# Two scans of a step made one instruction in the chunks that begin a sequence

## The edit

In even chunks the scans of m = 0 and m = 1 are one scan over 1024 contiguous columns. So that no state passes from one block to the other, the first decay column of m = 1 is zero there: it is set by a memset at the start and once more after the last m = 1 scan of each odd chunk, behind a wait for that scan, and ScalarE leaves this column out in even chunks. The one scan waits for both decays and raises `scanned` by 2 at its end. Odd chunks keep three scans.

```diff
-                            nc.scalar.activation(decay(n, m), delta[:, s, m, :], ACT.Exp,
+                            first = 1 if s == 0 and m == 1 else 0
+                            nc.scalar.activation(decay(n, m)[:, first:CH], delta[:, s, m, first:CH], ACT.Exp,
                                                  scale=a_neg[:, m, n:n + 1]).then_inc(decay_ready, 1)
...
-                nc.vector.sem_inc(scanned, MT)
+                nc.vector.memset(decay_ps[:, 1, 0:1], 0.0).then_inc(scanned, MT)
...
                 def scan(c, n, m):
...
+                    done = nc.vector.tensor_tensor_scan(hst[:, n % 2, m, :], decay(n, m), dbu[:, n % 2, m, :], init,
+                                                        ALU.mult, ALU.add)
+                    if c % 2 == 1 and n == N - 1 and m == 1 and c + 1 < NCH:
+                        done.then_inc(last_scanned, 1)
+                        dve.wait_ge(last_scanned, c // 2 + 1)
+                        done = nc.vector.memset(decay_ps[:, 1, 0:1], 0.0)
+                    done.then_inc(scanned, 1)
+
+                def scan_two(c, n):
+
+                    q = c * N + n
+                    dve.wait_ge(decay_ready, q * MT + 2)
+                    nc.vector.tensor_tensor_scan(hst[:, n % 2, 0:2, :].rearrange("p m t -> p (m t)"),
+                                                 decay_ps[:, :, :].rearrange("p m t -> p (m t)"),
+                                                 dbu[:, n % 2, 0:2, :].rearrange("p m t -> p (m t)"), 0.0,
+                                                 ALU.mult, ALU.add).then_inc(scanned, 2)
...
-                        for m in range(MT - 1):
-                            scan(c, n, m)
+                        if s == 0:
+                            scan_two(c, n)
+                        else:
+                            for m in range(MT - 1):
+                                scan(c, n, m)
```

More of the change, by code:

```diff
@@ L325, in mamba_moe @@
             scanned = sem("scanned")
+            last_scanned = sem("last_scanned")
             last_saved = sem("last_saved")
@@ L1224, in scan @@
                 def scan(c, n, m):
-                    q, s = c * N + n, c % 2
+                    q = c * N + n
                     dve.wait_ge(decay_ready, q * MT + m + 1)
[L1227 to L1230, removed]
+                    init = 0.0 if c % 2 == 0 else h_last[:, m, n:n + 1]
+                    done = nc.vector.tensor_tensor_scan(hst[:, n % 2, m, :], decay(n, m), dbu[:, n % 2, m, :], init,
[6 more added lines that the diff above has]
+                def scan_two(c, n):
+                    q = c * N + n
+                    dve.wait_ge(decay_ready, q * MT + 2)
[3 more added lines that the diff above has]
+                                                 ALU.mult, ALU.add).then_inc(scanned, 2)
                 def spread_b(c, n):
```

## What the kernel has to compute

```python
def _selective_scan(u, delta, A, Bm, Cm, Dv):
    deltaA = jnp.exp(delta[..., None] * A)
    deltaB_u = delta[..., None] * Bm[:, :, None, :] * u[..., None]

    def step(h, t):
        dA_t, dBu_t, C_t = t
        h = dA_t * h + dBu_t
        y = jnp.einsum('bdn,bn->bd', h, C_t)
        return (h, y)
    h0 = jnp.zeros(u.shape[:1] + A.shape, u.dtype)
    _, ys = jax.lax.scan(step, h0, (deltaA.transpose(1, 0, 2, 3), deltaB_u.transpose(1, 0, 2, 3), Cm.transpose(1, 0, 2)))
    y = ys.transpose(1, 0, 2)
    return y + u * Dv
```

## Baseline

| what | value |
|---|---|
| median of 3 runs | 1299.79 us (1297.52 to 1301.88) |
| profiled execution | 1301.51 us, span 1299.7 us |
| busy over the span | PE 90%, DVE 65%, POOL 55%, ACT 51% |
| VectorE busy in the 65 us from 450, 515, 580 | 60.4, 61.5, 62.5 us |
| VectorE scans from `decay_ps`, initial 0 (even chunks) | x128, mean 1199 ns |
| VectorE scans from `decay_sb`, initial 0 (even chunks) | x64, mean 1225 ns |
| VectorE `dbu`, 128x1536 | x128, mean 1729 ns |
| ScalarE decay into `decay_ps`, 128x512 | x256, mean 683 ns |

### Its profile

The page is one execution under the profiler, slowest core; times in us unless marked ns, Lnnn a source line. Parts: engine busy times, 40 slices in busy tenths (PEclk is TensorE's granted clock), DMA queues, the critical chain, the costliest instruction groups (busy, mean ns, idle before and its releaser), DMA issues.

```text
span 1299.7 us, 15398 instructions
## 1 busy us (share of the span) xinstructions
PE 1170.3 (90%) x4646; PEld 677.2 (52%) x4646; DVE 842.5 (65%) x1281; ACT 666.7 (51%) x1112; POOL 712.9 (55%) x353
## 2 busy tenths in 40 slices
PE   9888899899899899899989986788899999999995
PEld 3233244434334345335334343344498988888895
DVE  5477899899989989989999989992101111111110
ACT  3636647656755846846756754342144344344341
POOL 6644646657757667767666757764223333333333
PEclk9688889899979989979979978978999999999998
DMA  2101311221221141141132141119677787677770
GB/s 65 47 16 49 82 48 34 73 76 59 72 81 51 46 103 65 49 104 58 55 84 78 40 107 58 58 51 190 165 175 170 174 191 172 173 176 175 177 173 2
DMA packets 99953, 124.15 MB, mean 96 GB/s; under 512 B 11122, under 2 KB 88386, under 8 KB 99904
## 3 DMA queue, kind: packets, MB, share of 16 engines
q1 hardware_dynamic: 81760, 99.00, 27.1%
q0 software_dynamic: 18144, 24.59, 9.9%
HBM read 93.67 MB, written 22.77 MB: 90 GB/s over the span
## 4 chain that ended last, share of the span: by engine, by line
PE 43%; issue 31%; POOL 16%; DVE 3%; DMA 3%; ACT 2%; POOLq 0%; DVEq 0%; ACTq 0%
PE hp L1591 13%; PE yp L1607 12%; POOL hc L473 11%; PE y_ps L929 3%; PE b_bc L800 3%; POOL lists L456 3%; DMA du<-sp_one 3%; PE tr L1573 2%; PE work L837 2%; PE work L845 2%; PE work L836 2%; DVE hst L1228 2%; DVE dbu L1243 1%; POOL post_rstd L203 1%; PE work L883 1%
## 5 line engine op out<-in xcount | busy, mean ns | idle before, releaser
L473 POOL TENSOR_TENSOR hc<-hst,c_bc 128x1536 f32<-128x1536 f32 x128 | 442.7, 3459 | 269.0 <-DVE hst L1228 264.7
L929 PE MATMUL y_ps<-hc,ident 128*128 128x512 f32 x768 | 392.2, 651 | 6.0 <-POOL hc L473 6.0
L1510 POOL DMA_INDIRECT out<-ys,token x80 | 123.4, 1542 | 247.4 <-DVE ys L1658 203.5
L929 PEld LDWEIGHTS y_ps<-hc,ident 128*128 128x128 f32 x768 | 153.1, 207 | 198.9 <-issue 188.3
L1658 DVE TENSOR_SCALAR ys<-yp,gate_c 128x192 f32<-128x192 f32 x80 | 29.7, 413 | 314.6 <-PE yp L1607 314.6
L1243 DVE TENSOR_TENSOR dbu<-du,b_bc 128x1536 f32<-128x1536 f32 x128 | 221.3, 1729 | 10.0 <-PE b_bc L915 5.6
L682 ACT ACTIVATE decay_ps<-delta,a_neg 128x512 f32<-128x512 f32 x256 | 169.6, 683 | 98.3 <-DVE hst L1228 97.8
L1591 PE MATMUL hp<-xp,w_sb 64*128 64x256 f32 x1440 | 166.2, 382 | 4.4 <-ACT xp L1533 4.4
L1547 ACT ACTIVATE hid<-hp 128x512 f32<-128x512 f32 x120 | 67.3, 595 | 191.0 <-PE hp L1591 191.0
L1228 DVE TENSOR_TENSOR_SCAN hst<-decay_ps,dbu 128x512 f32<-128x512 f32 x128 | 148.3, 1199 | 24.6 <-ACT decay_ps L682 24.4
L1607 PE MATMUL yp<-w_sb,hid 128*128 128x192 f32 x960 | 162.6, 326 | 0.0
(11 more groups left out here) (171 smaller groups left out, 1159.6 us busy)
## 6 DMA issues: line engine op xcount, KB each, us to landing
c_bc<-c_scratch SPq DMA_DIRECT2D x64, 512.0 KB, 3.7
w_sb<-w SPq DMA_DIRECT2D x40, 576.0 KB, 5.4
w_sb<-w SPq DMA_DIRECT2D x40, 288.0 KB, 4.0
xt<-lists SPq DMA_DIRECT2D x40, 197.0 KB, 4.6
w_sb<-w SPq DMA_DIRECT2D x40, 192.0 KB, 3.9
du<-sp_one POOLq DMA_DIRECT2D x7, 768.0 KB, 8.3
delta<-du POOLq DMA_DIRECT2D x7, 768.0 KB, 5.8
lists<-pad SPq DMA_DIRECT2D x8, 591.0 KB, 10.9
```

Source lines behind the costliest of these rows:

```text
L473: nc.gpsimd.tensor_tensor(hc[:, n % HS, :, :], hst[:, n % 2, :, :], c_bc[:, (n // CG) % 2, n % CG:n % CG + 1, :].broadcast_to([P, MT, CH]) ...
L929: mm = nc.tensor.matmul(y_ps[:, m, :], ident[:, :], hc[:, n % HS, m, :], start=False, stop=(n == N - 1))
L1510: nc.gpsimd.indirect_dma_start(out, bass.IndirectOffsetOnAxis(token[:, i, t:t + 1], 0), ys[:, i, t, :], None, bounds_check=TOK - 1, oob_is ...
```

## Expected

The prediction took VectorE to bound the scan stage. It set 7.7 us of loss against 3.8 of gain, expected part of the loss to go into other waits, and took +4 us: 1304.0 us, range 1298.5 to 1308.5 us.

## On the chip

Run time went up by 0.78%.

The changed kernel takes 1309.45 us (median of 4 runs, 1309.12 to 1310.81), the kernel before 1299.43 us (4 runs, 1297.52 to 1301.88) beside it: ratio 1.0078, 95% interval 1.0059 to 1.0097. It is slower by 10.0 us. The two profiled executions differ by 8.0 us (spans 1307.7 and 1299.7 us), and all of it arises in the scan stage: the last scan starts at 884.67 us and before at 876.77 us, so 423 us follow it in both.

What follows compares the result with a forecast made beforehand.

Steps and rivals of the forecast that it cites:

- the loss in the first chunk: Chunk 0: VectorE waited five times, 20.7 us in all; half were let grow by 0.6 us, some 1.8 us lost.
- VectorE bounds the stage: Scan stage: VectorE is busy 60 to 63 us of every 65, so changes to its even-chunk queue mostly reach the end.
- one scan in place of two saves some 0.06 us a step: Even chunks: one instruction start less saves some 0.06 us, in 64 steps 3.8 us.
- 0.16 us fixed less 0.08 us of overlap: Cost of a scan: 0.16 us fixed, of which 0.08 us overlap the next instruction, assuming a scan column costs twice a `dbu` column.
- the late return of the first buffer: Even chunks: ScalarE begins a step's decays after both scans, leaving the silu burst behind them about 0.3 us later.
- The three places where ScalarE is late: Chunks 2, 4 and 6: longer scan waits of 0.9, 0.5 and 0.6 us, about 1.8 us a chunk, so 5.4 us.
- part of the loss would go into other waits: Scan stage: part of the loss goes into VectorE's other waits, on TensorE and DMA; +4 us was taken.
- The memsets, 0.5 us: VectorE: the three memsets with their waits add 0.5 us.

## Looking back

### Why the prediction was wrong

The prediction was 1304.0 us with a range of 1298.5 to 1308.5 us; the kernel takes 1309.45 us. The direction and the mechanism were right, the size was not. The step that failed is the loss in the first chunk, forecast as 1.8 us.

**The main cause.** One long scan must have both decays before it starts, and ScalarE makes the second about 0.6 us after the first. Where ScalarE runs behind, VectorE, which bounds this stage, waits that much longer: its waits for these decays grew from 24.4 to 35.8 us over the kernel (of the 11.4 us some 1.2 are TensorE's, see chunk 0 below), and the kernel got 10.0 us slower. With two scans kept and nothing changed but that the first waits for both decays, the kernel took 1310.68 us against 1296.4 us (ratio 1.0093, interval 1.0061 to 1.0124), all of the loss. With the buffers returned together as well, and still two scans, it took 1310.27 us (ratio 1.0092).

**That VectorE bounds the stage, and that one scan in place of two saves some 0.06 us a step: right.** VectorE's last scan came 7.90 us later in the profile, and the kernel ended 8.0 us later. Start to start, two scans of 512 columns took 2.23 us and one of 1024 takes 2.18. Over 64 steps that is 3.2 us, where 3.8 were forecast. (The forecast's own terms, 0.16 us fixed less 0.08 us of overlap, give 0.08 us a step, and it took 0.06.) The Trainium skill, "VectorE: DVE Perf Modes", section "The TRN2 errata — SBUF-src ops pay a fixed extra latency per instruction", says that with sources in SBUF a latency falls on each instruction whatever its size, so that one large tile pays it once; the 0.05 us agrees with that in kind (of the scan's inputs here one lay in SBUF).

**That the late return of the first buffer, and so ScalarE's later start, matters less than the wait for the second decay: right.** With two scans kept and only the first buffer returned late, the kernel took 1298.69 us against 1296.4 (ratio 1.0019, interval 0.9991 to 1.0047).

**The three places where ScalarE is late in chunks 2, 4 and 6 (behind the silu, behind the softplus, and behind the DMA that corrects the softplus), 0.9, 0.5 and 0.6 us: right in kind and, in chunk 4, nearly in size.** Added up they are 2.0 us a chunk; the forecast went on with 1.8. In chunk 4 the silu burst's wait grew by 0.86 us (0.38 to 1.24), the one behind the softplus by 0.64 (from none), that at the DMA correction by 0.61 (1.15 to 1.76), and one of 0.18 us came at the last step. Chunk 2 ran otherwise: its third wait vanished, because TensorE ran at the low one of its two levels earlier in the chunk and VectorE had already waited 2.50 us for TensorE; the waits for decays grew by 0.35 us only. In chunk 6 they grew by 0.61 us at the silu burst and by 0.67, 0.55 and 0.53 us at steps 8, 10 and 11 of its 16 (counted from 0), where none had been. Over chunks 2, 4 and 6 that is 5.0 us where 5.4 were forecast (summed from the timelines): that the total is so near is partly luck.

**Chunk 0, a loss of 1.8 us: this is the step that failed.** The forecast let half of five waits grow by 0.6 us (that is 1.5 us; it put 1.8). In fact all five grew and two came new, from 20.7 to 27.1 us in all, and the kernel lost 4.8 us in this chunk: it entered it 0.67 us ahead and left it 4.1 us behind. Three things make up the growth of 6.4 us.

First, the second decay: 0.6 us at each of steps 1 and 2, 0.54 at step 8, a new wait of 0.54 us at step 11, and 0.3 in smaller ones. This is the forecast's mechanism and its size for one wait, at more places.

Second, TensorE, about 1.2 us. The wait of step 1 grew by 1.56 us, and 0.95 of that came before it: the two matmuls whose result ScalarE evacuates ahead of the decays took longer. The kernel before, then the changed one:

```profile
68.39 1.12 PE L837 MATMUL work<-xn_b,w_in_b 64*128 64x512 f32 x2
```
```profile
67.71 2.07 PE L839 MATMUL work<-xn_b,w_in_b 64*128 64x512 f32 x2
```

The granted clock from 69 to 72 us was 0.96 in the first and 0.50 in the second, and six matmuls behind them took 4.62 us and not 4.39, which step 2's growth of 0.83 us has in it. It is not shown that the change caused this. In the kernel that only waits for both decays the matmuls started at 68.37 us, 0.02 us from the kernel before, with no wait grown until then, and took 2.07 us all the same; with only the late return of the buffer they took 1.13 us.

Third, step 14, where the wait grew not by 0.6 but by 2.6 us, because a loss that had gone into another wait came back. Before the change, VectorE, GpSimd and ScalarE there:

```profile
153.94 1.75 DVE L1243 TENSOR_TENSOR dbu<-du,b_bc 128x1536 f32<-128x1536 f32 x1 [1.81 <-PE b_bc L915]
...
160.26 2.34 DVE L1228 TENSOR_TENSOR_SCAN hst<-decay_ps,dbu 128x512 f32<-128x512 f32 x2 [3.43 <-ACT decay_ps L682]
```
```profile
148.35 0.99 POOL L426 DMA_DIRECT2D du<-sp_one  x1
```
```profile
156.64 1.48 ACT L644 ACTIVATE sp_one<-sp_one 128x1536 f32<-128x1536 f32 x1 [5.94 <-DMA du<-sp_one]
```

and after it, in the same order:

```profile
154.50 1.73 DVE L1258 TENSOR_TENSOR dbu<-du,b_bc 128x1536 f32<-128x1536 f32 x1
...
163.43 2.29 DVE L1242 TENSOR_TENSOR_SCAN hst<-decay_ps,dbu 128x1024 f32<-128x1024 f32 x1 [6.07 <-ACT decay_ps L684]
```
```profile
150.90 0.99 POOL L427 DMA_DIRECT2D du<-sp_one  x1
```
```profile
159.20 1.48 ACT L645 ACTIVATE sp_one<-sp_one 128x1536 f32<-128x1536 f32 x1 [7.60 <-DMA du<-sp_one]
```

At step 13 the changed kernel seemed to have won nearly all back: `dbu` starts 0.56 us later than before, as the 1.81 us of waiting for TensorE are gone. But GpSimd had issued the softplus DMA, which stands in its queue behind step 11's product, 2.55 us later (150.90 and not 148.35 us), and ScalarE's decays of step 14 stand behind that DMA (156.64 before, 159.20 now). So the scan of step 14 starts 3.17 us later. The forecast said that part of the loss would go into other waits (its 4 us are its 7.7 less 3.8, so it took nothing off for that); here such a wait hid it for one step only.

**The memsets, 0.5 us: right.** VectorE stands still for 0.07 us between the end of the two scans (278.76) and the memset behind them. From the pair's start to `dbu` it takes 2.57 us, where a pair without a memset takes 2.35 (476.71 to 479.06 in the timeline before), so 0.22 us three times, 0.7 us:

```profile
276.33 2.43 DVE L1230 TENSOR_TENSOR_SCAN hst<-decay_ps,h_last,dbu 128x512 f32<-128x512 f32 x2
278.83 0.06 DVE L1235 MEMSET decay_ps<- 128x1 f32 x1
278.90 1.75 DVE L1258 TENSOR_TENSOR dbu<-du,b_bc 128x1536 f32<-128x1536 f32 x1
```

**The sum.** 11.4 us more waiting for decays in even chunks and 0.7 us for memsets, less 3.2 us for the long scans, is 8.9 us. The profiled executions differ by 8.0; with the 0.67 us by which the changed one was ahead before the first scan it is 8.7, so all other waits together shrank by about 0.2 us (those for decays in the odd chunks by 1.6, from 3.3 to 1.7 us, while others grew). The remaining 2 us to the measured 10.0 are less than the spread of the kernel before, 4.4 us over its 4 runs.

**What stays open.** With the long scan kept only in seven of 16 steps, mostly ones where ScalarE was on time, the kernel took 1303.46 us, 6.9 us above the 1296.53 us of the kernel before, though the coupling was gone from nearly all late steps in its profile. If the wait for the second decay at late steps were the whole cost, it should have been within 4 us. A cost of the long scan, its memset or its zero column that no trace shows isn't ruled out for this variant; for the change itself it isn't needed, since without all three the loss was as large. The runs of this variant fall into groups that go with the mean granted TensorE clock (0.925 to 0.928 for those of 1300.5 to 1303.7 us, 0.919 to 0.921 for those of 1307.9 to 1313.5 us). Whether a shifted rhythm of the scan stage makes TensorE's low level more frequent, and so is a part of the change's 10 us too, was not settled.

### What to carry to other kernels

Joining two instructions saves one fixed cost (here 0.05 us), but joins their waits: the one waits for the later of the inputs, and gives back both buffers at its end. Before doing it, look where the producer is behind and not how often it is on time; here a few late steps in each chunk outweighed the gain of all 64 steps. When a delay seems absorbed by another engine's wait, follow what was issued later because of it (here a DMA 2.55 us late) before crossing the loss off. And before putting a longer wait down to an edit, look whether it is there in a kernel without the edit at that step: here 0.95 us of one came with TensorE's low clock.

### What the runs showed of the hardware

- A scan over 1024 columns with its decays in PSUM took 2.27 us on average and 2.18 us from start to start, one over 512 columns 1.20 and 1.115 us: the time goes with the columns, and little is fixed.
- Where the decay lay in PSUM, scans ran beside GpSimd's product at full speed (1.20 us). With the decay in SBUF the two took turns: a pair of scans 5.51 us and not 2.31, or the product 5.36 us and not 3.45. With two scans the kernel was 162 us above the kernel before (1459.32 against 1297.83 us) and with one 74 us (1372.06 us, some 64 more than the change costs), and the rows show why: between two scans the product could get in (it ended at 566.54 and the second scan ran after it), and into the one long scan it couldn't (the scan ended at 537.99 us, and the product 3.3 us later).
- TensorE's granted clock changes level (1.2 and 2.4 GHz) at another time of the same chunk from one profile to the next. In chunk 0 two matmuls that started at 68.39 and 68.37 us in two kernels took 1.12 and 2.07 us. In chunk 2 the clock was 0.50 from 362 to 374 us before the change and 0.50 from 356 to 362 us after it. Around there VectorE's steps were 5.5 us behind those of the kernel before, then 8.5, and 4.7 at the chunk's end:

```profile
356.00:362.00 6.00, 3.40 (x14) 1.53 (x11) 5.06 (x25) 2.97 (x5) 3.81 (x5) 0.99 0.50 109
362.00:368.00 6.00, 6.00 (x7) 1.49 (x7) 5.35 (x4) 2.37 (x4) 5.45 (x3) 0.50 0.50 98
368.00:374.00 6.00, 6.00 (x7) 2.27 (x8) 5.56 (x5) 3.97 (x9) 2.58 (x1) 0.50 0.05 17
```
```profile
356.00:362.00 6.00, 6.00 (x16) 4.30 (x17) 3.32 (x5) 1.65 (x4) 2.23 (x3) 0.50 0.80 172
362.00:368.00 6.00, 6.00 (x20) 2.86 (x20) 4.50 (x21) 3.38 (x5) 5.82 (x4) 0.90 0.44 96
368.00:374.00 6.00, 6.00 (x14) 1.95 (x13) 5.93 (x11) 4.11 (x9) 4.12 (x3) 1.00 0.50 98
```

The first of these is the kernel before and the second the changed one, each by stretches of 6 us: length, busy us (and instructions) of TensorE, its weight loads, VectorE, ScalarE and GpSimd, granted clock, DMA share and GB/s. TensorE was busy for the whole of every stretch at 0.50. Before the fall in the kernel before it had been busy for 3.40 us of 6.
